# Row tiles handled in four pairs, with the reciprocal roots computed on GpSimd

**Profile.** How to read it: one execution, slowest core, us unless ns; L and a number is a source line. 1 busy time by engine, 2 the same in 40 slices (tenths; PEclk the granted TensorE clock), 3 DMA queues, 4 the chain that set the end, 5 groups by cost and what they waited for, 6 DMA issues and landing times.

```text
span 395.9 us, 5803 instructions; the slowest of 8 cores (394.2 to 395.9 us)
## 1 busy us (share of the span) xinstructions
PE 366.5 (93%) x1828; PEld 200.9 (51%) x1828; DVE 319.9 (81%) x501; ACT 155.4 (39%) x187; POOL 62.0 (16%) x48
## 2 busy tenths in 40 slices
PE   1397999999998999899999998999999999999995
PEld 0342444685787678782344743444454444444441
DVE  2767899959999999999977988988876666666566
ACT  2536625475340052642045466566722222222220
POOL 0110110000000133100024606754410000000000
PEclk9999999999999999999999999999999999999999
DMA  7996245100000001304904501531000200000002
GB/s 202 295 311 149 73 93 138 30 0 2 0 2 0 1 2 31 129 2 113 290 6 107 140 23 53 162 107 54 2 2 1 105 3 0 2 1 0 2 0 108
DMA packets 17097, 27.09 MB, mean 68 GB/s; under 512 B 3109, under 2 KB 8357, under 8 KB 16810
## 3 DMA queue, kind: packets, MB, share of 16 engines
q1 hardware_dynamic: 16130, 23.30, 19.6%
q0 software_dynamic: 640, 3.28, 3.9%
q10 hardware_dynamic: 296, 0.12, 0.1%
HBM read 22.96 MB, written 2.10 MB: 63 GB/s over the span
## 4 chain that ended last, share of the span: by engine, by line
PE 59%; DVE 23%; issue 9%; POOL 3%; ACT 3%; DMA 2%; DVEq 1%; SPq 0%; ACTq 0%; POOLq 0%
PE ps L390 16%; PE ps L391 16%; PE ps L392 16%; PE ps L556 5%; DVE xres L1341 2%; DVE prod L1065 2%; DMA x_sb<-in_x 2%; DVE y_parts L1147 2%; PE ps L416 1%; POOL y L1412 1%; PE ps L570 1%; PE ps L440 1%; PE ps L466 1%; POOL rstd L1422 1%; ACT up L712 1%
## 5 line engine op out<-in xcount | busy, mean ns | idle before, releaser
L1341 DVE SCALAR_TENSOR_TENSOR xres<-ps,pick,xres 128x512 f32<-128x512 f32 x128 | 86.8, 741 | 0.3 <-DVE rstd L901 0.3
L466 PE MATMUL ps<-z,fwd 128*128 128x256 f32 x256 | 56.8, 381 | 2.1 <-DVE prod L1069 1.4
L846 ACT ACTIVATE relu<-ps,b 128x512 f32<-128x512 f32 x32 | 22.0, 687 | 91.9 <-PE ps L392 91.9
L1327 DVE TENSOR_TENSOR hid_lo<-relu,hid_hi 128x512 f16<-128x512 f32 x32 | 26.2, 820 | 38.7 <-ACT hid_hi L849 38.7
L466 PEld LDWEIGHTS ps<-z,fwd 128*128 128x128 f32 x256 | 48.1, 190 | 10.4 <-issue 4.0
L390 PE MATMUL ps<-ht_hi,w_hi 128*128 128x512 f16 (+1 forms) x136 | 49.8, 366 | 0.1
L391 PE MATMUL ps<-ht_lo,w_hi 128*128 128x512 f16 (+1 forms) x136 | 49.8, 366 | 0.0
L392 PE MATMUL ps<-ht_hi,w_lo 128*128 128x512 f16 (+1 forms) x136 | 49.8, 366 | 0.0
L390 PE MATMUL ps<-w_hi,hid_hi 128*128 128x512 f16 x128 | 48.5, 379 | 0.8 <-DVE xres L1341 0.6
L392 PE MATMUL ps<-w_hi,hid_lo 128*128 128x512 f16 x128 | 48.5, 379 | 0.0
L391 PE MATMUL ps<-w_lo,hid_hi 128*128 128x512 f16 x128 | 48.5, 379 | 0.0
(11 more groups left out here) (181 smaller groups left out, 554.0 us busy)
## 6 DMA issues: line engine op xcount, KB each, us to landing
wst<-in_w1t SPq DMA_DIRECT2D x8, 512.0 KB, 4.3
wst<-in_w2t SPq DMA_DIRECT2D x8, 512.0 KB, 4.0
x_sb<-in_x SPq DMA_DIRECT2D x8, 256.0 KB, 7.5
inw_f<-in_in_w SPq DMA_DIRECT2D x2, 1024.0 KB, 11.3
decay<-in_decay SPq DMA_DIRECT2D x4, 512.0 KB, 13.0
xres<-in_x SPq DMA_DIRECT2D x8, 256.0 KB, 8.2
out<-xres SPq DMA_DIRECT2D x8, 256.0 KB, 2.4
inw_f<-in_in_w SPq DMA_DIRECT2D x2, 512.0 KB, 8.8
```

Source lines behind the costliest of these rows:

```text
L466: last = mm(o, fwd[:, at, :], z[Z_OF[kind, h]][:, pos, src, :], start=src == 0, stop=src == 1)
L846: fn(relu[n % 2][:, :], bank(B_HID[n % 3]), ACT.Relu, bias=b1[:, n % NE:n % NE + 1]).then_inc(h_r, 1)
L1327: tt(hid_lo[n % NHB][:, :], relu[n % 2][:, :], hid_hi[n % NHB][:, :], ALU.subtract).then_inc(h_l, 1)
L1341: stt(x1, bank(B_ACC + t), pick[m][:, t * NE + e:t * NE + e + 1], x1, ALU.mult, ALU.add).then_inc(o_d, 1)
```

**Starting point.**

| | us |
|---|---|
| median of 3 runs | 408.37 (407.75 to 409.02) |
| span of the profiled execution, slowest of 8 cores | 395.9 |
| TensorE (PE) busy | 366.5 (93%) |
| VectorE (DVE) busy | 319.9 (81%) |
| ScalarE (ACT) busy | 155.4 (39%) |
| GpSimd (POOL) busy | 62.0 (16%) |

**Computes.**

```python
def attn(u):                                   # u = layernorm(x), 1024 x 512
    up = (u @ in_w + in_b).T                   # 1536 x 1024: 12 blocks of 128 channels
    uc = short_conv3(up, short_w) + short_b    # 3 taps along the rows
    x0, x1, v = split(uc, 3)
    h = sin(freq * (z @ w1 + b1)); h = sin(freq * (h @ w2 + b2)); h = sin(freq * (h @ w3 + b3))
    k = ((h @ wo) * decay).T                   # the long filter
    vx = v * x1
    y = irfft(rfft(vx, 2048) * rfft(k, 2048))[:1024] + vx * filt_bias
    return (y * x0).T @ out_w + out_b
x = x + attn(layernorm(x))
x = x + routed_ffn(layernorm(x))               # 16 blocks of 128 hidden units, the top 4 per row
```

**Patch.** The row tiles are handled in four pairs. Statistics are aggregated by pair; the whole root (power, Newton step, and the shift used by ScalarE) is computed by GpSimd, in four turns. The first two blocks are projected in pieces of 256 columns, one piece when a pair of tiles is there. The third block goes to banks 0 and 1, and the later ones alternate between the old pairs of banks. VectorE's list is reordered: the second third of the input weights is split in two parts, the small convolution tables come later, the third filter layer's steps come after the first two convolutions. The load of the last third of the input weights is issued ahead of the loads of the inverse transform's matrices, both now behind the wait for the last tap.

```diff
-        DVE_X, ACT_X, HALF = (1, 3, 4, 6), (0, 2, 5, 7), NT // 2
-        X_BANK = (0, 1, 7, 3, 5, 0, 1, 7)
+        DVE_X, ACT_X, HALF, PAIR = (1, 3, 5, 7), (0, 2, 4, 6), NT // 2, 2
+        X_BANK = (0, 1, 7, 3, 0, 1, 7, 0)
...
-            return (2, 4)[BLOCK_USES.index(use) % 2]
+            at = BLOCK_USES.index(use)
+            return 0 if at == 2 else (2, 4)[(at - (at > 2)) % 2]
...
-            at = BLOCK_USES.index(use) - 2
+            at = BLOCK_USES.index(use)
+            at -= 2 if at > 4 else 3
...
+            sp.dma_start(out_b, a["out_b"].unsqueeze(0)).then_inc(ob_in, 16)
+            sp.wait_ge(k_tap, NT)
+            load_inw(0, 0, 4)
...
-                    at = X_BANK.index(X_BANK[t])
+                    at = max(i for i in range(t) if X_BANK[i] == X_BANK[t])
...
-            def project_half(s, c):
-                g = ORDER[s] % NG
-                pe.wait_ge(inw_l[2], g // 2 + 1)
+            def project_pair(s, t):
+
+                b, g = block_bank(("p", s)), ORDER[s] % NG
+                js, ts = slice(g * P, (g + 1) * P), slice(t * P, (t + PAIR) * P)
+                o = ps[:, b * HF + t * P:b * HF + (t + PAIR) * P]
                 for k in range(KD):
-                    project_part(s, k, range(c, c + 1))
+                    last = mm3(o, (inw_hi[:, 2, k, js], inw_lo[:, 2, k, js]), (xt_hi[:, k, ts], xt_lo[:, k, ts]), k == 0, k == KD - 1)
+                if t == NT - PAIR:
+                    last.then_inc(up_mm, 1)
+
+            def wait_third(s):
+                third, g = divmod(ORDER[s], NG)
+                pe.wait_ge(inw_l[third], g // 2 + 1)
 
             pe.wait_ge(zt_in, 16)
             filter_layer(0)
             pe.wait_ge(const_in, 16)
-            for t in range(HALF):
+            for t in range(0, 2):
+                transpose_x(t)
+            for t in range(2, 4):
                 transpose_x(t)
             pe.wait_ge(inw_l[2], 1)
-            pe.wait_ge(xt_l, HALF)
-            project_half(0, 0)
-            for k in range(2):
-                project_part(1, k, range(1))
-            for t in range(HALF, NT):
+            pe.wait_ge(xt_l, 2)
+            project_pair(0, 0)
+            project_pair(1, 0)
+            pe.wait_ge(xt_l, 4)
+            project_pair(0, 2)
+            for t in range(4, 6):
                 transpose_x(t)
-            for k in range(2, KD):
-                project_part(1, k, range(1))
+            project_pair(1, 2)
             pe.wait_ge(fw_in, 16)
             filter_layer(1)
+            pe.wait_ge(xt_l, 6)
+            project_pair(0, 4)
+            for t in range(6, 8):
+                transpose_x(t)
+            project_pair(1, 4)
             pe.wait_ge(xt_l, NT)
-            project_half(0, 1)
-            project_half(1, 1)
-            filter_layer(2)
-            pe.wait_ge(inw_l[1], 1)
-            project(2)
+            project_pair(0, 6)
+            project_pair(1, 6)
+            wait_third(2)
+            for k in range(KD):
+                if k == KD - 1:
+                    filter_layer(2)
+                project_part(2, k)
+            wait_third(3)
+            project(3)
             pe.wait_ge(f_sin, 3)
             pe.wait_ge(f_ev, 3)
+            pe.wait_ge(up_ev, 3)
             for j in TAPS[:4]:
                 taps(j)
-            project(3)
+            wait_third(4)
+            project(4)
             for j in TAPS[4:]:
                 taps(j)
-            for s in range(4, 8):
+            wait_third(5)
+            for s in range(5, 8):
                 project(s)
             for p in range(NPAIR):
...
-                act.wait_ge(nm_d, 1 + t // HALF)
+                act.wait_ge(nm_d, 1 + t // PAIR)
...
+            norm_x(0)
+            split_x(0)
+            split_x(1)
             split_inw(2, 0, 2)
-            norm_x(0)
             norm_x(2)
-            for t in range(HALF):
-                split_x(t)
-            norm_x(5)
-            norm_x(7)
             sine(0)
-            for t in range(HALF, NT):
-                split_x(t)
+            split_x(2)
+            split_x(3)
+            norm_x(4)
+            split_inw(2, 2, 4)
+            split_x(4)
+            split_x(5)
+            split_inw(1, 0, 2)
+            norm_x(6)
+            split_x(6)
+            split_x(7)
+            split_inw(1, 2, 4)
             take_layer(1)
-            split_inw(2, 2, 4)
-            split_inw(1, 0, 4)
-            sine(1)
             act.wait_ge(tabs, 4)
             act.wait_ge(inw_l[2], 2)
             evacuate(0)
+            sine(1)
+            evacuate(1)
             take_layer(2)
-            evacuate(1)
+            act.wait_ge(inw_l[1], 2)
+            evacuate(2)
             sine(2)
-            for s in range(2, 6):
+            for s in range(3, 6):
                 evacuate(s)
             split_last_inw()
...
-            def root_x(turn, meanwhile=None):
-                tiles = slice(HALF * turn, HALF * (turn + 1))
-                mean = tables["meanvar"][:, 2 * tiles.start:2 * tiles.stop].rearrange("p (i k) -> p i k", k=2)[:, :, 0]
-                inverse_root(tiles, tables["meanvar"], tables["rstd"], tables["newton"], ag_d, rs_d, turn, meanwhile)
-                stt(tables["shift"][:, tiles], mean, -1.0, tables["rstd"][:, tiles], ALU.mult, ALU.mult).then_inc(nm_d, 1)
-
             def norm_x(t):
+                dve.wait_ge(nm_d, 1 + t // PAIR)
...
+            def stats_pair(first):
+                stats_x(first)
+                stats_x(first + 1)
+                aggregate(slice(first, first + PAIR), tables["stats"], tables["meanvar"], st_d, ag_d)
+
+            def filter_steps(n, steps):
+                for i in steps:
+                    filter_step(n, i)
+
+            stats_pair(0)
+            filter_steps(0, range(0, 2))
+            stats_x(2)
+            filter_steps(0, range(2, 5))
             norm_x(1)
+            stats_x(3)
+            aggregate(slice(2, 4), tables["stats"], tables["meanvar"], st_d, ag_d)
+            split_x(0)
+            split_x(1)
             norm_x(3)
             low_inw(2, 0, 0, 2)
-            for t in (4, 5):
-                stats_x(t)
-            for t in range(HALF):
-                split_x(t)
-            for t in (6, 7):
-                stats_x(t)
-            aggregate(slice(HALF, NT), tables["stats"], tables["meanvar"], st_d, ag_d)
-            root_x(1, lambda: filter_step(0, 0))
-            norm_x(4)
-            norm_x(6)
-            for i in range(1, 5):
-                filter_step(0, i)
-            for t in range(HALF, NT):
-                split_x(t)
+            stats_pair(4)
+            split_x(2)
+            split_x(3)
+            norm_x(5)
+            stats_pair(6)
+            split_x(4)
+            split_x(5)
+            conv_tables()
+            norm_x(7)
+            low_inw(1, 0, 0, 2)
+            split_x(6)
+            split_x(7)
             low_inw(2, 1, 2, 4)
-            for i in range(5):
-                filter_step(1, i)
-            low_inw(1, 0, 0, 4)
-            for i in range(5):
-                filter_step(2, i)
+            low_inw(1, 1, 2, 4)
+            filter_steps(1, range(5))
             short_conv(0)
             short_conv(1)
+            filter_steps(2, range(5))
             for j in TAPS[:4]:
...
-            def power_x(turn):
-                power(slice(HALF * turn, HALF * (turn + 1)), tables["rstd"], tables["newton"], rs_d, turn)
+            def root_x(turn):
+                tiles = slice(PAIR * turn, PAIR * (turn + 1))
+                mean, var = (tables["meanvar"][:, 2 * tiles.start:2 * tiles.stop].rearrange("p (i k) -> p i k", k=2)[:, :, i]
+                             for i in range(2))
+                r, w = tables["rstd"][:, tiles], tables["newton"][:, tiles]
+                half, shift = tables["half_var"][:, tiles], tables["shift"][:, tiles]
+                pool.wait_ge(ag_d, tiles.stop)
+                g_.tensor_scalar(w, var, EPS, None, ALU.add).then_inc(rs_d, 1)
+                g_.tensor_scalar(half, var, EPS, -0.5, ALU.add, ALU.mult).then_inc(rs_d, 1)
+                g_.tensor_scalar(shift, mean, -1.0, None, ALU.mult).then_inc(rs_d, 1)
+                pool.wait_ge(rs_d, 7 * turn + 3)
+                tt(r, w, minus_half[:, tiles], ALU.pow).then_inc(rs_d, 1)
+                pool.wait_ge(rs_d, 7 * turn + 4)
+                tt(w, half, r, ALU.mult).then_inc(rs_d, 1)
+                pool.wait_ge(rs_d, 7 * turn + 5)
+                tt(w, w, r, ALU.mult).then_inc(rs_d, 1)
+                pool.wait_ge(rs_d, 7 * turn + 6)
+                g_.tensor_scalar(w, w, 1.5, None, ALU.add).then_inc(rs_d, 1)
+                pool.wait_ge(rs_d, 7 * turn + 7)
+                tt(r, w, r, ALU.mult).then_inc(rt_d, 1)
+                pool.wait_ge(rt_d, turn + 1)
+                tt(shift, shift, r, ALU.mult).then_inc(nm_d, 1)
...
-            for i in range(2):
-                power_x(i)
+            for i in range(NT // PAIR):
```

(28 more changed lines are left out.)

**Predicted.** The prediction took a start relay up to 40 us, then TensorE and VectorE's chain, as bounds. Of TensorE's 7 us it let 5.5 to 6 through, beside 5 us estimated for VectorE, giving 402.6 us, range 398.8 to 408.0.

**Effect.** Change in run time: +0.5%.

The changed kernel is slower, by 0.5%. Its median was 409.94 us where the kernel before, run beside it, had 407.78 us: a ratio of 1.005 with a 95% interval of 1.0034 to 1.0065. Forecast were 402.6 us and a gain of 1.4%.

The account below looks back on a forecast made before the run.

Parts of the forecast that it names:

- two tiles instead of four before the first root: Start of the kernel: the first root needs two x tiles, so the first transposes begin near 11.5 us, not 14.53.
- the last splits near 29 us and the third block near 32 us: Start relay: last tile splits end near 29 us, not 31.2; third block starts near 32 us, not 40.09.
- TensorE's gain of 7 us: TensorE at the third block: about 7 us gained by the earlier start, with the filter product of 1.08 us still to come.
- the forecast of 11.5 us: TensorE's first transposes: they should begin near 11.5 us, not 14.53.
- The estimate of 2.6 us from the last splits to the third block: TensorE behind the last splits: one 256-column pair of each block left, 24 half-width matmuls, 2.6 us.
- VectorE's gain of 5 us: VectorE loses the small root operations and idles less: 5 us, with a 4.95 us hole from 80 us as reserve.
- the give-back: Part of the gain lost again, to later transform loads and slow early matmuls: of 7 us, 5.5 to 6 remain.
- Later matrix loads: GpSimd: four roots in a row start its transform loads some 4 us later; ScalarE already waited 0.4 us for their last part.
- The moved loads of the inverse matrices: Moving the inverse loads frees the queue for the transform loads; no size given.
- The early matmuls at half pace: TensorE's early matmuls took 0.43 us against 0.22 us later; a start in pieces may keep them so for longer.
- The rival on the other side: Small GpSimd operations cost nearly 1.02 us each, 8 us a pair; last tile near 42 us, about 418 us; slower: chance 0.14.
- the likeliest case: Whole kernel: faster, at 402.6 us, with chance 0.77.

Follow-up runs that it names:

- with the roots undone: Changed kernel with the Newton steps and shifts of its four pair roots back on VectorE: 409.06 us beside 413.21 us changed; 0.9975 of the kernel before on another chip.

**Why the prediction was wrong.**

**The main cause: the root on GpSimd, in the middle of a serial relay, with the next pair's statistics queued behind it.** Forecast was that two tiles instead of four before the first root bring everything forward. Measured, a pair's root took GpSimd 3.4 us (the first one 4.2 us), and the whole root of four tiles took 2.4 us before, with only the power on GpSimd and the Newton step on VectorE. It is paid four times instead of twice, and on VectorE the normalisation that waits for it stands ahead of the next pair's statistics. VectorE waited 6.5 us for shifts. With the Newton steps put back on VectorE (a split or the first filter steps fill its wait for the power) and all else left as changed, the kernel took 409.06 us where the changed one took 413.21 us on the same chip: 1.0% for this one part. The reverse agrees: the kernel before with nothing but its roots moved to GpSimd went from 413.23 to 415.64 us. And with the statistics taken a pair earlier, so that less of the root's latency is exposed, the changed kernel took 410.86 us against 413.23 us for the kernel before. So a long root costs time only where the next step stands behind it: the roots could have stayed on GpSimd. The Trainium skill (GPSIMD Engine Reference, section Engine selection) puts elementwise work on VectorE; at these sizes the trace agrees in direction, with 0.34 us from one dependent operation to the next on GpSimd and 0.26 us on VectorE.

**The step that failed: the last splits near 29 us and the third block near 32 us.** The forecast had no term for the root's move to GpSimd and let the four turns overlap. The changed kernel ended its splits at 35.34 us (31.17 us before) and started its third block at 38.10 us (40.09 us before). With the filter product of 1.08 us that it still owed, TensorE's gain of 7 us was 0.9 us. Over all eight cores it was nearly nothing (third block at 38.43 to 40.09 us before, at 36.89 to 38.81 us changed). By the end of the fourth block and the first four taps it was gone: 52.42 us (50.43 + 1.99) against 52.56 us, when the kernel before starts its second taps with the same blocks done. The root's place is not all of the miss. With the Newton steps back on VectorE the first transposes began at 11.84 us, close to the forecast of 11.5 us, but the last splits still ended at 32.71 us and the third block started at 35.48 us. So some 3.5 us of the gain were missing whoever computed the root: four pairs in a row, each with its own statistics, root, transposes and splits, took longer than forecast. Which link holds them was not isolated. The estimate of 2.6 us from the last splits to the third block was right (2.76 us).

**VectorE's gain of 5 us was a loss of 3.5 us.** Its idle time was not filled, as forecast, but grew by the waits for shifts and by 3.0 us for the taps. The first butterfly began at 66.11 us and not 62.58 us. VectorE's order at the taps was not the reason: with a convolution put ahead of them, the wait moved from the first taps to the last ones, the butterfly began at 66.88 us and the kernel took 414.25 us beside 413.23 us for the kernel before. How much of the time this lateness cost was not isolated.

**Part of the give-back was seen, its size was not.** Later matrix loads were forecast at 4 us. They started at 31.67 us and not 22.89 us, and TensorE waited 2.96 us for them. The sum should have carried that as a floor: an earlier TensorE gains nothing while the matrices land when they do. In the kernel before ScalarE took the last of them at 73.03 us; the forecast's own 4 us later is 77 us, past the 75.37 us at which the transforms began before. The moved loads of the inverse matrices did free the queue, as forecast, where they had been: the first high part, for which GpSimd waited 10.13 us before, took 4.85 us. So a start 8.8 us later became an end 5.4 us later (78.48 us). The early matmuls at half pace, which the forecast feared would last longer, ended at 23.96 us instead of 25.82 us. How much of the 0.5% is the wait for the matrices stays open: the run that moved the loads between the roots removed the wait, but it made the roots late, and it took 414.65 us. It is in part the same cause, as the loads are issued behind the last root: on the chip where both ran, five of eight cores waited for the matrices in the changed kernel and none with the Newton steps back on VectorE.

**The wait for the matrices also cost clock.** On the slowest core of the first profile TensorE stood from 76.57 us to 79.53 us, and the granted clock fell to 0.50, the lower of its two levels (1.2 and 2.4 GHz), for the first transforms. Three stretches of that core (TensorE's matmuls in brackets, the clock third from the end), and then the last stretch on core 7, which had waited 1.04 us and kept its clock:

```profile
76.00:78.00 2.00, 0.58 (x3) 0.00 (x0) 1.89 (x3) 0.00 (x0) 0.00 (x0) 0.81 0.38 70
78.00:80.00 2.00, 0.47 (x1) 0.50 (x2) 2.00 (x2) 0.82 (x3) 0.00 (x0) 0.59 0.00 0
80.00:84.00 4.00, 4.00 (x11) 3.10 (x11) 3.84 (x3) 0.00 (x0) 0.00 (x0) 0.50 0.01 4
```

```profile
80.00:84.00 4.00, 4.00 (x20) 3.54 (x19) 3.90 (x3) 1.01 (x2) 0.00 (x0) 1.00 0.02 4
```

It did 11 transforms where core 7 did 20. At core 7's 0.2 us a transform that is an estimate of 2 us lost. It happened on three of the eight cores there, which had waited 1.86 to 3.08 us, and on one in the changed kernel's profile on the last chip; two cores that had waited 0.85 and 2.18 us there kept 0.81. It is no term of the forecast, and how many of the timed runs have it is not known.

**The clock: a wrong base.** The first profile of the kernel before had a span of 395.9 us beside a median time of 408.37 us, and the text ahead of the prediction put the gap down to how the timed runs are measured. Wherever a time and the spans of its cores are both on record, the time is 1.5 to 2.2 us above the slowest core, so that gap is not in the measuring. That profile came at a granted clock of 0.993 to 1.000; on another chip the same kernel got 0.936 to 0.978 and took 412.6 us. The sum was thus made on rows of a faster clock than the timed runs had. There VectorE is most of the chain behind 75 us; at the lower clock TensorE is busy all of 20 us in each of the three stretches from 120 to 180 us, where it was busy 18.00, 19.95 and 18.87 us at the full clock. That TensorE's place counts for more there is a reading of these rows, not an isolated effect; it fits that, with the roots undone, the gain over the kernel before was 0.25% at the full clock and 0.9% at the lower. Either is less than the 1.4% forecast, so the root's place explains the sign of the outcome and not the whole distance from the forecast. The Trainium skill (TensorE: Matmul & The Clock Gate, section Seeing it yourself) tells of a current limit that grants 13/16 of the clock to a whole die when several of its cores run dense matmuls. The 0.81 granted from 140 to 160 us, in the kernel before (core 2) and in the changed one (core 1) on the last chip, agrees with its level; that one chip granted all eight cores 0.993 or more for the same work does not agree with its being the rule.

**The rival on the other side** was small operations that cost nearly the power's time, 8 us a pair and 418 us in all. They mostly cost 0.2 us each, 0.34 us with the wait between them, and the power of two columns 0.71 us, 3.4 us a pair in all. Its direction was right and its size was not, and the likeliest case should have taken a part of it.

**What stays open.** In the first measurement the changed kernel was 0.5% slower (1.0034 to 1.0065), on the last chip level (413.21 and 412.93 us). The times outside the spans differ too: 1.9 us for the changed kernel and 1.5 to 1.6 us for the kernel before and for the one with the roots undone; the cause of that 0.3 to 0.4 us is open. The changed kernel wasn't run on the chip with the full clock. The share of the pairs, of the 256-column pieces and of the third block's banks in the gain that the roots hide was not separated.

**What to carry to other kernels.**

A chain of short dependent operations costs by its length more than by its elements (0.2 us for most of them here, with two columns or with four): count the operations and the handovers, and see what stands behind the wait in the queue of the engine that gets the result. Splitting this stage into four turns paid when the next pair's first step was issued ahead of the wait for the present root (410.86 us beside 413.23 us before) or when the root was short (409.06 us beside 412.93 us), and not without either. Before summing from a profile, compare its span and granted clock with the timed runs; here they were 12 us apart, and the rows were not those of the runs to be forecast.

**What the runs showed of the hardware.**

Chips differ. The same kernel, on the same inputs, took 397.1, 407.8, 412.9 and 413.2 us (medians) in four measurements, with mean granted clocks of 0.993 to 1.000 in the profile on the fastest chip and 0.936 to 0.978 in that on one of the slower. The four pairs with the Newton steps on VectorE were worth a different amount on each: 0.25% on the fastest, 0.9% on a slower one.

The third of the four low parts of the transform matrices, loaded by GpSimd, met SyncE's loads. In the changed kernel this part, of 288 KB, took 11.03 us where the two of 512 KB before it took 5.45 and 5.13 us; from 61.43 us on the last input weights (1024 KB) and the inverse matrices (1600 KB) were loaded beside it.

```profile
50.08 5.45 DMA fwd<-in_fwd_lo
...
56.14 5.13 DMA fwd<-in_fwd_lo
...
61.97 11.03 DMA fwd<-in_fwd_lo
```

The input weights alone nearly do it, and the moved inverse matrices seem to add little. In the kernel before, the same part had the input weights alone beside it, and its successor was issued 10.0 us after it (11.6 us changed):

```profile
59.07 0.81 POOL L1400 DMA_DIRECT2D fwd<-in_fwd_lo  x1 [5.09 <-DMA fwd<-in_fwd_lo]
69.11 0.81 POOL L1400 DMA_DIRECT2D fwd<-in_fwd_lo  x1 [9.23 <-DMA fwd<-in_fwd_lo]
```

With the roots undone it was issued at 57.12 us, ahead of SyncE's loads from 58.83 us on, and its successor at 61.45 us; in the changed kernel on the same chip these were 64.10 us and 75.72 us.
